# Attention steps taken in turns of two, with corrections after both score blocks, a joint squaring, and weight preparation moved among the V tiles

**Profile.** How to read it: one execution, slowest core, us unless ns; L and a number is a source line. 1 busy time by engine, 2 the same in 40 slices (tenths; PEclk the granted TensorE clock), 3 DMA queues, 4 the chain that set the end, 5 groups by cost and what they waited for, 6 DMA issues and landing times.

```text
span 1890.2 us, 32646 instructions; the slowest of 8 cores (1883.2 to 1890.2 us)
## 1 busy us (share of the span) xinstructions
PE 1777.9 (94%) x11150; PEld 706.3 (37%) x11314; DVE 1132.0 (60%) x1223; ACT 1226.7 (65%) x1329; POOL 130.7 (7%) x137
## 2 busy tenths in 40 slices
PE   4799999999999999999999999999996887999997
PEld 2344443333333333333333333333332232444443
DVE  5454425757576575657657476675756786544544
ACT  3122238888888998889889888988886992111111
POOL 1000101100100110010011001001000000000000
PEclk9899999999999999999999999999997998999999
DMA  6233233123112311411321131131113334313111
GB/s 195 78 101 108 82 84 88 49 36 91 63 46 47 97 57 28 104 48 49 69 72 60 28 102 45 52 71 57 63 28 98 123 84 166 101 52 105 67 45 45
DMA packets 178306, 141.03 MB, mean 75 GB/s; under 512 B 114208, under 2 KB 155296, under 8 KB 178144
## 3 DMA queue, kind: packets, MB, share of 16 engines
q1 hardware_dynamic: 161424, 79.38, 17.1%
q0 software_dynamic: 16000, 58.86, 8.2%
q10 hardware_dynamic: 720, 0.69, 0.1%
HBM read 79.98 MB, written 58.85 MB: 73 GB/s over the span
## 4 chain that ended last, share of the span: by engine, by line
PE 87%; SPq 4%; issue 4%; DMA 2%; DVE 2%; ACT 2%; ACTq 0%; DVEq 0%; POOL 0%; POOLq 0%
PE av L563 22%; PE sc L521 18%; PE fp L475 18%; PE sc L454 9%; PE sc L653 9%; PE fp L672 5%; SPq L352 2%; PE fp L497 2%; SPq L360 2%; PE av L446 2%; PE sc L537 1%; PE sc L544 1%; ACT tb L1067 1%; DMA ws<-wot 1%; DMA tb<-bavd 1%
## 5 line engine op out<-in xcount | busy, mean ns | idle before, releaser
L879 DVE TENSOR_TENSOR ac<-ac,tb 128x1024 f32<-128x1024 f32 x480 | 577.6, 1244 | 360.8 <-ACT tb L1073 360.2
L1067 ACT ACTIVATE tb<-sc,cst 128x1024 f32<-128x1024 f32 x512 | 545.6, 1117 | 148.6 <-PE sc L521 69.5
L1073 ACT ACTIVATE tb<-tb 128x1024 f32<-128x1024 f32 x512 | 513.7, 1061 | 0.0
L563 PE MATMUL av<-tb,vb 128*64 128x512 f32 x2048 | 502.4, 611 | 6.1 <-ACT tb L1073 5.0
L521 PE MATMUL sc<-qb,kb 64*128 64x512 bf16 (+8 forms) x3792 | 401.5, 341 | 27.9 <-ACT tb L1067 27.4
L475 PE MATMUL fp<-xnt,wh 128*128 128x512 bf16 x1419 | 346.3, 381 | 20.6 <-issue 17.6
L521 PEld LDWEIGHTS sc<-qb,kb 64*128 64x128 bf16 x3792 | 151.2, 95 | 347.2 <-issue 246.7
L563 PEld LDWEIGHTS av<-tb,vb 128*64 128x64 f32 x2048 | 125.5, 137 | 251.7 <-issue 249.8
L475 PEld LDWEIGHTS fp<-xnt,wh 128*128 128x128 bf16 x1536 | 132.1, 98 | 201.0 <-issue 70.7
L653 PE MATMUL sc<-xnt,kb 128*128 128x512 bf16 x752 | 168.7, 382 | 1.1 <-issue 0.3
L454 PE MATMUL sc<-kb,xnt 128*128 128x512 bf16 x497 | 132.9, 384 | 2.4 <-ACT xnt L994 1.5
(11 more groups left out here) (87 smaller groups left out, 1008.2 us busy)
## 6 DMA issues: line engine op xcount, KB each, us to landing
banddram<-pt POOLq DMA_DIRECT2D x32, 1024.0 KB, 5.0
bl<-banddram SPq DMA_DIRECT2D x576, 32.0 KB, 2.5
tb<-x SPq DMA_DIRECT2D x32, 512.0 KB, 3.5
cl<-banddram SPq DMA_DIRECT2D x576, 2.0 KB, 1.9
ws<-wat SPq DMA_DIRECT2D x16, 512.0 KB, 8.1
vb<-vdram SPq DMA_DIRECT2D x8, 1024.0 KB, 6.2
ws<-wft SPq DMA_DIRECT2D x16, 512.0 KB, 3.6
out<-vb POOLq DMA_DIRECT2D x16, 512.0 KB, 2.9
```

Source lines behind the costliest of these rows:

```text
L563: mm = e.matmul(AV[hh * 64:hh * 64 + 64, b * 512:b * 512 + 512], VB[:, vo:vo + 64], TB[:, to:to + 512], start=(c == 0), stop=(c == 15), ti ...
L879: e.tensor_tensor(acc, acc, tt, ALU.add).then_inc(v_add, 1)
L1067: e.activation(out=TB[:, to:to + 1024], in_=SC[g % 2][:, 0:1024], func=AF.Relu, bias=cc(SNB), scale=1.0).then_inc(a_re, 1)
L1073: e.activation(out=TB[:, to:to + 1024], in_=TB[:, to:to + 1024], func=AF.Square).then_inc(a_t, 1)
```

**Timings so far.**

| | before |
|---|---|
| time, median of 3 (lowest to highest) | 1889.67 us (1889.51 to 2071.48) |
| time of the profiled execution | 1891.74 us |
| its span, slowest core | 1890.2 us |
| TensorE matmul busy | 1777.9 us (94%) |
| ScalarE busy | 1226.7 us (65%) |
| VectorE busy | 1132.0 us (60%) |
| clip of one block, ScalarE L1067, mean | 1117 ns, x512 |
| square of one block, ScalarE L1073, mean | 1061 ns, x512 |
| add of one block, VectorE L879, mean | 1244 ns, x480 |

**Reference program.**

```python
x = x + attn(layernorm(x))            # x: 8 x 2048 x 1024, float32
x = x + layernorm(x) @ ternary(weight).T

def attn(y):                          # 16 heads of 64
    q, k, v = split(y @ Wa.T + ba)
    scores = q @ k.T
    rp = clip(pos_k - pos_q, -16, 16) + 16
    scores = (scores + einsum('qd,qkd->qk', q, rel_emb[rp])) / 8
    t = relu(scores + sn_bias) ** 2
    return (t / (t.sum(-1) + 1e-8)) @ v @ Wo.T + bo

def ternary(w):
    scale = max(mean(abs(w)), 1e-5)
    return clip(round(w / scale), -1, 1) * scale
```

**Modification.**

- Steps run on TensorE in turns of two: scores of an odd step, half a projection unit (12 matmuls instead of twice 6), scores of the next step, then four context groups instead of twice two.
- The corrections of a step stand behind the scores of both its blocks, in front of the projection or the context. The corner correction uses a stationary operand of 128 columns, most of them zero, in place of 32 columns.
- ScalarE squares both blocks of a step in one operation of 2048 elements, VectorE adds them in one. The high halves of Q, K and of the weight slices, and that of the context, are made on VectorE, no longer on ScalarE.
- The output and last-layer weights are loaded and prepared among V tiles 3 to 14, written to HBM (6 MB), and read back in step 1 of the last pair.
- In the head stage only the identity matrix is waited for ahead of the first transposes, the second transposed tile has a PSUM buffer of its own, and each tile's transposes stand in the middle of the V tile before. The row sums of both blocks stand together behind the context; the first output-projection tile stands between the last context groups.

```diff
+        def differences(s):
+            for b in near(ls):
+                ...
-                        bank[96:128, hh * 512 + corner[0] - q0:hh * 512 + corner[1] - q0],
-                        CL[:, n % 4 * 32:n % 4 * 32 + 32],
+                        bank[:, hh * 512 + corner[0] - q0:hh * 512 + corner[1] - q0],
+                        CL[:, n % 4 * 128:n % 4 * 128 + 128],
...
-                proj(w % 2, 0 if w < 4 else 2048, w % 4, 6 * r, 6 * r + 6)
...
+            m0 = 0 if ls % 4 == 1 else 12
+            proj(w % 2, 0 if w < 4 else 2048, w % 4, m0, m0 + 12)
...
+        for s in range(1, NSTEP, 2):
+            if s == 1:
+                between(s)
+            scores(s, 0)
+            scores(s, 1)
+            differences(s)
+            if s > 1:
+                between(s)
+            if s + 1 < NSTEP:
+                scores(s + 1, 0)
+                scores(s + 1, 1)
+                differences(s + 1)
+                for g in range(2 * s - 2, 2 * s + 2):
+                    context(g)
+                if (s + 1) % 16 == 0:
+                    row_sum((s + 1) // 16 - 1, 0)
+                    row_sum((s + 1) // 16 - 1, 1)
...
+        def square(s):
+            to = 2 * s % NTB * 1024
+            for b in range(2):
+                e.wait_ge(a_re[b], s + 1)
+            e.activation(out=TB[:, to:to + 2048], in_=TB[:, to:to + 2048],
+                         func=AF.Square).then_inc(a_t, 2)
...
+        def split_q(p, i):
+            e.wait_ge(p_f, u_q(p, i) + 1)
+            e.tensor_scalar(QB[:, o:o + 512], FP[:, fo:fo + 512], cc(BQ8 + p), None,
+                            ALU.add).then_inc(v_q, 1)
...
+            if p == NPAIR - 1 and ls == 1:
+                e.wait_ge(p_f, u_k(p, 3) + 1)
+                e.wait_ge(g_w[0], 16 * 8)
+                for part in range(3):
+                    e.dma_start(out=X[:, part * 8192:part * 8192 + 8192],
+                                in_=wp_d[:, part * 8192:part * 8192 + 8192]
+                                ).then_inc(c_wp, 16)
...
             for dc in range(NDC):
+                if dc == 4 and t + 1 < NT:
+                    transposes(t + 1, v_lo, a_tc, v_tc, p_t, AVB, t + 1)
                 v_part(t, dc)
...
-        first_norm(0)
-        e.wait_ge(c_const, 80)
+        e.wait_ge(c_id, 16)
         e.tensor_copy(out=IDB[:], in_=IDS[:, 0:256]).then_inc(v_set, 1)
```

More of the change, by code:

```diff
@@ L145, in b_p, with near, first_block @@
     return u_p(p, i) % 2 if p == 0 else i % 2
+def near(ls):
+    return [b for b in range(2) if any(windows(ls // 16, ls % 16, b))]
+def first_block(ls):
+    return 1 if near(ls) == [0] else 0
 def build():
@@ L165, in build @@
     cl_d = nc.dram_tensor("ctxlo", [D, S], BF16, kind="Internal").ap()
+    wp_d = nc.dram_tensor("wprep", [NP, 24576], BF16, kind="Internal").ap()
     es = contextlib.ExitStack()
@@ L300, in wv, with ln_sem, items, stage @@
         return (WV0 if dc < 4 else WV1)[:, dc % 4 * 1024:dc % 4 * 1024 + 1024]
[L304 to L309, removed]
+    def ln_sem(t):
+        return (v_l0[t], 0) if t < 2 else (v_ln, 9 * (t - 2))
+    def items(t):
+        return range(2 * t - 6, 2 * t - 4) if 3 <= t < 15 else ()
+    def stage(n):
+        return CH if n % 2 == 0 else BL
     def sync_program(e):
@@ L321, in load_slice, with load_item, load_wv @@
             ).then_inc(cs, 16)
+        def load_item(n):
+            if n < 2:
+                e.wait_ge(v_w, n + 1)
+            else:
+                e.wait_ge(v_pr, n - 1)
+            src = wot_d if 8 <= n < 16 else wft_d
+            e.dma_start(out=WS[:, n % 2 * 1024:n % 2 * 1024 + 1024],
+                        in_=src[n % 8 * 128:(n % 8 + 1) * 128, :]).then_inc(c_ws[n % 2], 16)
+        def load_wv(dc):
+            e.dma_start(out=wv(dc), in_=wat_d[dc * 128:(dc + 1) * 128, 2 * D:3 * D]
+                        ).then_inc(c_wv[dc], 16)
         load_x(0)
         load_x(1)
-        for dc in range(NDC):
-            e.dma_start(out=wv(dc), in_=wat_d[dc * 128:(dc + 1) * 128, 2 * D:3 * D]
-                        ).then_inc(c_wv[dc], 16)
+        for dc in range(4):
+            load_wv(dc)
         load_x(2)
+        for dc in range(4, NDC):
+            load_wv(dc)
         load_slice(0, 0, c_wq)
         load_slice(1, D, c_wk)
[L331 to L334, removed]
+        for t in range(3, NT + 4):
+            if t < NT:
+                lns, lnb = ln_sem(t - 3)
+                e.wait_ge(lns, lnb + 9)
+                load_x(t)
+            for n in items(t - 4):
+                load_item(n)
+        e.wait_ge(v_pr, 23)
         load_slice(0, 128, c_wq)
-        e.wait_ge(v_w, w_k(0))
+        e.wait_ge(v_pr, 24)
         load_slice(1, D + 128, c_wk)
@@ L417, in load_ctx @@
                 ).then_inc(c_cx[qb % 2], 16)
+        for b in range(2):
+            e.wait_ge(p_sc[b], NSTEP - 32)
         e.wait_ge(g_c[0], 32 * 8)
         load_ctx(0)
+        for b in range(2):
+            e.wait_ge(p_sc[b], NSTEP)
         load_ctx(1)
@@ L437, in tensor_program, with transposes @@
     def tensor_program(e):
-        def transposes(t, vl, ac, vc, pt):
+        def transposes(t, vl, ac, vc, pt, bank, free):
             e.wait_ge(vl, t + 1)
-            if t >= 1:
-                e.wait_ge(ac, t)
-                e.wait_ge(vc, t)
+            if free >= 1:
+                e.wait_ge(ac, free)
+                e.wait_ge(vc, free)
             for part in range(2):
@@ L494, in row_sum @@
                 e.wait_ge(v_add, 32 * (hf + 1))
[L495 removed]
+                e.wait_ge(v_f, u_s(hf, 0))
             for hh in range(2):
[L497 removed]
+                mm = e.matmul(FP[hh * 64:hh * 64 + 64, b * 512:b * 512 + 512], ONE[:, 0:64],
                               AC[:, b * 1024 + hh * 512:b * 1024 + hh * 512 + 512],
@@ L501, in row_sum, with scores @@
             mm.then_inc(p_f, 1)
-        def scores(p, h, c, b):
-            g = group(p, h, c, b)
+        def scores(s, b):
+            p, ls = s // 32, s % 32
+            h, c = ls // 16, ls % 16
             q0 = 1024 * h + 512 * b
-            bank = SC[g % 2]
-            if g >= 2:
-                e.wait_ge(a_re, g - 1)
+            bank = SC[b]
+            if s >= 1:
+                e.wait_ge(a_re[b], s)
             else:
-                e.wait_ge(v_v, 15 + g)
+                e.wait_ge(v_v, 15 + b)
             if h == 0 and b == 0 and c % 4 == 0:
@@ L525, in scores @@
                             start=(k == 0), stop=(k == 2), tile_position=(hh * 64, 0))
-            if main or corner:
+            if b not in near(ls):
+                mm.then_inc(p_sc[b], 1)
+        def differences(s):
+            p, ls = s // 32, s % 32
+            h, c = ls // 16, ls % 16
+            for b in near(ls):
+                q0 = 1024 * h + 512 * b
+                bank = SC[b]
+                main, corner = windows(h, c, b)
                 n = p * NBL + BINDEX[(h, c)]
                 e.wait_ge(c_b[n % 4], 128 * (n // 4 + 1))
[L529 to L534, removed]
+                if main:
+                    for blk in range(2):
+                        w0 = 128 * c - 16 + 64 * blk
+                        s0, s1 = max(main[0], w0), min(main[1], w0 + 64)
+                        if s1 <= s0:
+                            continue
+                        for hh in range(2):
+                            bo = n % 4 * 512 + (hh * 2 + blk) * 128
+                            mm = e.matmul(
+                                bank[:, hh * 512 + s0 - q0:hh * 512 + s1 - q0],
+                                BL[:, bo:bo + 128], IDB[:, 192 + s0 - w0:192 + s1 - w0],
+                                start=False, stop=True, skip_group_check=True)
+                if corner:
@@ L596, in tensor_program, with between @@
                 e.wait_ge(v_f, u_p(0, i - 1) - 1)
+                if i == 2:
+                    e.wait_ge(v_fa, 1)
+                    o = b_p(0, 1) * 512 + 300
+                    e.matmul(FP[:, o:o + 1], ONE[:, :], cc(ACC), start=True, stop=True)
                 band(0, i - 1)
-        for s in range(NSTEP + 2):
+        def between(s):
             p, ls = s // 32, s % 32
[L601 to L621, removed]
-                proj(w % 2, 0 if w < 4 else 2048, w % 4, 6 * r, 6 * r + 6)
[L623 to L638, removed]
@@ new lines, in between @@
+            if p == NPAIR - 1:
+                return
+            w = ls // 4
+            base = u_base(p)
+            if ls == 1:
+                e.wait_ge(v_w, w_q(p + 1))
+            if ls == 17:
+                e.wait_ge(v_w, w_k(p + 1))
+            if ls % 4 == 1:
+                e.wait_ge(v_f, (base + 1 if p >= 1 else 11, base + 2, u_p(p + 1, 0) + 1,
+                                u_p(p + 1, 1) + 1, base + 10, u_p(p + 1, 3) + 1,
+                                u_k(p + 1, 0) + 1, u_k(p + 1, 1) + 1)[w])
@@ new lines, in between @@
+            m0 = 0 if ls % 4 == 1 else 12
+            proj(w % 2, 0 if w < 4 else 2048, w % 4, m0, m0 + 12)
```

(190 more changed lines are left out.)

304 lines of the change are left out of this document (104 added, 200 removed).

**Forecast.** TensorE was taken to bound pairs 0 to 6, ScalarE the last pair. Savings of 28 + 12 + 30 - 5 + 15 + 5 = 85 us gave 1805 us, range 1775 to 1842.

**After the run.** Faster: a run takes 3.6% less time than it did.

| | before | after |
|---|---|---|
| time, median | 1889.83 us | 1821.84 us |
| ratio, 95% interval | | 0.9637 (0.9615 to 0.9659) |
| time of the profiled execution | 1891.74 us | 1819.86 us |
| its span, slowest core | 1890.2 us | 1818.3 us |
| TensorE matmul busy | 1777.9 us (94%) | 1731.5 us (95%) |

The change is 3.6% faster, 68 us, inside the range and 17 us less than forecast. Some executions run with one die at a lower clock; ratios and verdicts leave them out, a bare median may not. Where did the 71.9 us of the two spans come from? The ends of the stages can be read from the first and last start of a group of matmuls.

The account below looks back on a forecast made before the run.

Parts of the forecast that it names:

- what was named first: Pairs 0 to 6: TensorE sets the time, busy through nearly every slice; each change of matmul kind costs 0.11 to 0.15 us.
- The step on the turns: Pairs 0 to 6: turns of two have four changes of kind instead of six, 0.25 us less per turn, 28 us.
- The step on the corrections: Corrections behind both blocks no longer split scores, corner keeps the full array: 0.15 us in 70 to 80 steps, 12 us.
- The step that failed: Last pair: ScalarE becomes the limit; 5.2 us a step falls to 4.2 to 4.3, 32 steps about 30 us shorter.
- the reading back: The 6 MB read back may hold up band loads once, some 5 us lost.
- ScalarE's step: Two clips of 1.12 us and one square of about 2.0 us, 4.2 us per step; hidden in a 9.1 us turn.
- The head: Head stage: waits for the identity and the second tile, 18.6 and 10.5 us, cut to perhaps half, 15 us saved.
- The way into the last stage: Earlier context and weights at the last stage may give 5 us.
- The way to the other side: ScalarE-TensorE loop in each turn: 0.8 us over 112 turns gives back about 90 us, to 1893 us; slower 0.03.

**Why the prediction was right, and where it was not.**

The forecast was 1805 us with a range of 1775 to 1842; measured were 1821.84 us against 1889.83, 68 us less where 85 had been forecast.

- The main cause of the gain is what was named first: TensorE sets the time of pairs 0 to 6, and it pays for each change of the array's shape. This stage became 46.5 us shorter of 72. With only the turns of two undone there it took 21.2 us longer; with only the corrections' new place and shape undone, 26.2 us longer. What ScalarE was relieved of did not bring it: with the squares and adds taken apart again this stage changed by 1.2 us.
- That the sum came out near is in part luck. The corrections brought about 14 us more than forecast and the last pair 14 us less; of the 13 us by which the spans fall short of the 85 forecast, the turns make 7 and the head stage 5.
- The step on the turns (0.25 us for each of 112 turns, 28 us) was right in mechanism and price, and its count of changes too high: a plain turn fell from 9.34 to 9.08 us, but in the 9 of 16 turns with corrections only one change of kind goes, 0.16 us, because corrections and projection share a shape. 21 us were measured.
- The step on the corrections (0.15 us in 70 to 80 steps, 12 us) was mis-sized by half: 17 steps of each of seven pairs have a corner, 119 in all. Putting only the corner back to 32 columns cost 15.6 us in this stage, 0.13 us a corner, and the rest of the corrections' old form 10.6. So the number of steps was counted too low, and the price of a step, 26.2 us over 119 or 0.22 us, too.
- The step that failed is the last pair, "about 30 us shorter" less 5 for the reading back: 11.0 us. The weight waits were truly there: with the preparation left out of the old kernel the pair fell from 154.5 to 126.0 us. But the stretch was read as 5.2 us a step up to the final row sum, which put 16 us of the way out into the steps, so up to the last scores a step had taken 4.8 us (154.5 over 32). And the order of the turns was not thought through where there is no projection: scores of two steps then stand back to back. In the turns without corrections this costs nothing, since ScalarE sets their pace, 8.03 us a turn. In the turns with corrections TensorE waits up to 2.2 us for the clips and runs the next scores at half the clock, and the first turn took 10.77 us where two single steps took 8.02. With single steps in this pair alone it took 136.9 us instead of 143.5. The reading back held a band load up by 7.4 us, close to the 5 forecast.
- ScalarE's step was put at 4.2 us with a joint square; it took 4.01 us, and 3.90 with the squares apart. So the joint square was no help: with squares and adds apart the kernel took 1820.73 us, the same. That ScalarE sets the last pair's pace was right for the turns without corrections.
- The head gained 10.4 us of 15: the first transposes start at 16.3 us instead of 18.6, because they now wait for the normalized first tile itself; it is the later waits for tiles that fell most, from 14.8 us to about 5. The forecast had put a wait of 10.5 us down to the second tile; 9.8 of it is the third tile's, at 62.6 us, and fell to 2.7, and the second tile's was 5.0 and is gone.
- The way into the last stage gained 4.0 us (5 forecast). TensorE's idle waits around the last row sums (11 us) are gone, since the first output-projection tile now fills them. But VectorE's chain from the first row sum to the first normalized tile starts only 2.7 us sooner, 15.7 us after the last scores instead of 18.4, and still takes 20.8 us (23.3 before). TensorE waits for its end, 9.7 us ahead of the first transposes, so most of the idle time was moved, not removed.
- The way to the other side, a loop between ScalarE and TensorE in each turn, did not come in pairs 0 to 6, where 2.7 us of projection cover two clips of 2.1 us. It did come in the turns with corrections of the last pair.
- At the start of pair 0 the changed kernel lost 3.0 us, which the forecast does not have: TensorE waits 3.6 us for projection weights that VectorE prepares, and 3.0 for a load of V.

**What to carry to other kernels.**

Where TensorE is the limit, count the changes of array shape in the order of its matmuls, and give small matmuls the shape of their neighbours even if most of the operand is zero: the change to a 32-column shape and back cost 0.13 us each time. Before turning steps into pairs, ask stage by stage what fills the wait that the longer turn opens, and which engine sets the pace there: where it was ScalarE the wait cost nothing, and where TensorE came late it cost 2.7 us in one turn. When operations are merged, take the distance of starts from the trace, not busy time, and see what the merged one must now wait for.

**What the hardware showed that had not been expected.**

- A matmul shape of its own for 2 to 4 tiny matmuls is dear: from the first correction to the projection 0.42 us with a 128\*32 corner, 0.23 us with a 128\*128 one.
- One square of 2048 elements takes 1.91 us, and from its start to the next operation 1.82; two of 1024 need 1.89. The merger saved 0.07 us and cost 0.18 in waiting for the clip ahead of it.
- Three transfers of 2 MB, issued at 1358.3 to 1359.2 us on the queue that loads the bands, landed after 11.0 to 22.0 us each, and a small band load issued behind them kept TensorE waiting for 7.4 us, 10.3 us in the trace with single steps in the last pair. No run of the changed kernel leaves these transfers out, so their part in the wait is read from the order of the loads alone.
